# A two-layer transformer block kernel: gate rows stored first, weight casts moved behind the values, maxima of unit 8 later, first MLP weights loaded later, products of ones at the end

**Profiler page.** How to read it: one execution, slowest core, us unless ns; L and a number is a source line. 1 busy time by engine, 2 the same in 40 slices (tenths; PEclk the granted TensorE clock), 3 DMA queues, 4 the chain that set the end, 5 groups by cost and what they waited for, 6 DMA issues and landing times.

```text
span 712.9 us, 14729 instructions
## 1 busy us (share of the span) xinstructions
PE 643.9 (90%) x5630; PEld 567.6 (80%) x5630; DVE 439.1 (62%) x854; ACT 405.2 (57%) x703; POOL 339.4 (48%) x371
## 2 busy tenths in 40 slices
PE   7798779999999998787999987999999999999976
PEld 6675668999998987676887866878787978878866
DVE  4643654757565755666767766677686868564330
ACT  2225366656566656445475765757576675757522
POOL 4305628525252526247082675826547281824433
PEclk8977779999999999899899998999999999999999
DMA  7557965454545466203232543321304132320100
GB/s 212 126 101 177 182 146 123 84 135 85 135 81 139 88 153 134 59 2 100 75 89 73 165 99 111 88 81 44 110 19 118 52 96 56 85 68 10 42 26 17
DMA packets 105643, 67.50 MB, mean 95 GB/s; under 512 B 43575, under 2 KB 101465, under 8 KB 105574
## 3 DMA queue, kind: packets, MB, share of 16 engines
q1 hardware_dynamic: 95182, 53.91, 31.5%
q0 software_dynamic: 5184, 8.00, 4.8%
q10 hardware_dynamic: 5208, 4.65, 2.4%
HBM read 30.27 MB, written 7.11 MB: 52 GB/s over the span
## 4 chain that ended last, share of the span: by engine, by line
PE 37%; DVE 17%; SPq 14%; POOL 11%; DMA 8%; issue 7%; ACT 5%; ACTq 1%; POOLq 0%; DVEq 0%
PE ps L1392 10%; SPq L360 10%; PE ps L1598 8%; PE ps L1618 5%; POOL g_lo L536 3%; DVE mx L1118 3%; PE ps L1508 2%; PE ps L1435 2%; DVE z L1050 2%; SPq L344 2%; POOL qk_row L544 2%; DMA stack<-qk_h 2%; POOL stack L499 2%; DVE rs L1104 2%; DMA gate_a<-gates_scratch 2%
## 5 line engine op out<-in xcount | busy, mean ns | idle before, releaser
L536 POOL TENSOR_TENSOR g_lo<-g_y,g_hi 128x768 fp32r<-128x768 f32 x48 | 88.0, 1842 | 183.7 <-ACT g_hi L793 183.7
L1598 PE MATMUL ps<-hs,w 128*128 128x256 f32 (+1 forms) x1008 | 136.9, 291 | 6.4 <-ACT g_y L788 3.3
L1598 PEld LDWEIGHTS ps<-hs,w 128*128 128x128 f32 (+1 forms) x1008 | 127.2, 193 | 12.7 <-ACT g_y L788 6.1
L769 ACT ACTIVATE prob<-ps 128x1024 f32<-128x1024 f32 x96 | 95.0, 1024 | 39.1 <-PE ps L1542 19.6
L788 ACT ACTIVATE g_y<-ps 128x256 f32<-128x256 f32 x144 | 54.8, 383 | 71.0 <-PE ps L1598 65.9
L1618 PE MATMUL ps<-w,g_hi 128*128 128x288 f32 x576 | 91.8, 302 | 0.0
L1392 PE MATMUL ps<-wqkv,hs 128*128 128x288 f32 (+1 forms) x448 | 76.8, 325 | 8.4 <-ACT qk_row L736 7.1
L1118 DVE TENSOR_REDUCE mx<-ps 128x4 f32<-128x1024 f32 x64 | 75.1, 1220 | 13.7 <-PE ps L1508 13.7
L1618 PEld LDWEIGHTS ps<-w,g_hi 128*128 128x128 f32 x576 | 79.9, 188 | 2.6
L1392 PEld LDWEIGHTS ps<-wqkv,hs 128*128 128x128 f32 (+1 forms) x448 | 68.0, 209 | 12.7 <-ACT qk_row L736 7.5
L521 POOL TENSOR_TENSOR hs<-y,hs 128x512 fp32r<-128x512 f32 x32 | 47.8, 1493 | 37.5 <-DVE hs L1060 37.5
(11 more groups left out here) (144 smaller groups left out, 1193.5 us busy)
## 6 DMA issues: line engine op xcount, KB each, us to landing
stack<-qk_h SPq DMA_DIRECT2D x84, 126.0 KB
stack<-qk_l SPq DMA_DIRECT2D x42, 126.0 KB
stack<-qk_h POOLq DMA_DIRECT2D x40, 126.0 KB, 3.9
w_raw<-in_w SPq DMA_DIRECT2D x6, 432.0 KB, 6.1
stack<-qk_l POOLq DMA_DIRECT2D x20, 126.0 KB, 4.7
xp<-in_x SPq DMA_DIRECT2D x16, 144.0 KB, 4.6
v_scratch<-qk_row SPq DMA_DIRECT2D x16, 144.0 KB, 3.3
v_sb<-v_scratch SPq DMA_DIRECT2D x8, 288.0 KB, 5.7
```

Source lines behind the costliest of these rows:

```text
L536: pool.tensor_tensor(g_lo[:, 3 * j:3 * j + 3, :], g_y[:, (u + j) % 2, :, :], g_hi[:, 3 * j:3 * j + 3, :].bitcast(F32), ALU.subtract).then_ ...
L769: act.activation(prob[:, at:at + 2, :], ps[:, bank:bank + 2, :], ACT.Exp).then_inc(exp_done, 1)
L1598: ins = pe.matmul(ps[:, (W0, W1)[m % 2], 0:TOK], w1[0:rows, b, m * P:(m + 1) * P], hs[0:rows, 1, a, :], start=(n == 0), stop=(n == len(PAS ...
```

**Old kernel.**

- median of 3 runs: 719.05 us
- profiled execution, own time: 714.73 us
- profiled execution, span: 712.9 us
- mean granted clock: 0.943 of full
- TensorE busy: 643.9 us (90%)
- VectorE, ScalarE, GpSimd busy: 62%, 57%, 48%
- chain of waits, largest shares: TensorE 37%, VectorE 17%, SyncE's queue 14%, GpSimd 11%, DMA 8%

**Computes.**

```python
# block 0; ada = silu(c) @ ada_w + ada_b gives shift, scale and gate of attention and of the MLP
x = x + gate_msa * attention(layernorm(x) * (1 + scale_msa) + shift_msa)
x = x + gate_mlp * (gelu(modulated(layernorm(x)) @ fc1_w + fc1_b) @ fc2_w + fc2_b)
# block 1: the same shape with rmsnorm, rmsnorm on q and k for each head, tanh on the gates, tanh-gelu
gate_msa, gate_mlp = jnp.tanh(gate_msa), jnp.tanh(gate_mlp)
q, k = rmsnorm(q), rmsnorm(k)
attn = softmax(q @ k.T * 18 ** -0.5)
```

**Modification.** Five pieces move or are added.

- SyncE stores the gate rows of block 1 early in step 6, not behind the waits for the MLP of unit 4. 
- In step 9 ScalarE converts the three parts of block 1's second MLP weights behind the values (pieces 4 and 5, and the first gelu), not behind pieces 0, 1 and 4.
- The maxima of unit 8 come behind pieces 1, 2, 4 and 6 of step 7, not ahead of piece 0 and behind 1, 3 and 6. Their transpose comes behind piece 10, not 9.
- ScalarE's queue loads block 0's first MLP weights behind the maxima of unit 1 in step 0, not ahead of the pieces.
- TensorE does 10 and 6 products of ones (128x512) in step 16, ahead of the transposes of unit 15 and of its first MLP product. The last output is stored in two halves, each as soon as it is there.

```diff
 def max_after(u, front):
     if layer_of(u) == 1:
+        if u == NB:
+            return (1, 2, 4, 6), 10
         return ((-1, 1, 3, 6), 9) if front else ((-1, 0, 2, 4), 6)
...
             def store_x(u):
-                sp.wait_ge(x_mlp, 2 * u + 2)
-                sp.dma_start(to[u % NB].rearrange("(t p) d -> p t d", p=P), xr[:, u % 2, :, :]).then_inc(stored, 16)
+                rows = to[u % NB].rearrange("(t p) d -> p t d", p=P)
+                if u < NU - 1:
+                    sp.wait_ge(x_mlp, 2 * u + 2)
+                    sp.dma_start(rows, xr[:, u % 2, :, :]).then_inc(stored, 16)
+                else:
+                    for t in range(NT):
+                        sp.wait_ge(x_mlp, 2 * u + t + 1)
+                        sp.dma_start(rows[:, t, :], xr[:, u % 2, t, :]).then_inc(stored, 16)
...
                     stack_tail(X)
+                if n == 6:
+                    store_gates(1)
                 if O == 7:
...
                     load_piece(n)
-                if n == 6:
-                    store_gates(1)
...
-                if n == 0:
-                    load_w1(0)
                 if second:
                     o_copy(S, 3)
...
                         gelu(O, m)
+                        if G == 7 and m == 0:
+                            w2_high(1, 2)
...
-                        if G == 7 and i in (0, 1, 4):
-                            w2_high(1, (0, 1, 4).index(i))
+                        if G == 7 and i >= 4:
+                            w2_high(1, i - 4)
...
                         negate_max(X)
                         max_rows(X)
+                        if n == 0:
+                            load_w1(0)
...
+            def keep_busy(bank, count):
+                for _ in range(count):
+                    pe.matmul(ps[:, bank, :], ones_r[:, :], ones_r[:, :].unsqueeze(1).to_broadcast([P, 4, P]), start=True, stop=True)
...
+                if O == NU - 1:
+                    keep_busy(S0, 10)
                 if is_unit(O):
                     pe.wait_ge(gated_done, 2 * O + 2)
                     transpose_z(O, 1)
...
                 down(7)
+                if O == NU - 1:
+                    keep_busy(S0, 6)
```

More of the change, by code:

```diff
@@ L466, in _ @@
                 step(n)
-            sp.wait_ge(stored, 16 * NU)
+            sp.wait_ge(stored, 16 * (NU + 1))
         @block.gpsimd
@@ L1713, in step @@
                         condition_piece(n, X)
-            def keep_busy(bank, count):
-                for _ in range(count):
-                    pe.matmul(ps[:, bank, :], ones_r[:, :], ones_r[:, :].unsqueeze(1).to_broadcast([P, 4, P]), start=True, stop=True)
             pe.wait_ge(ones_set, 1)
```

**Effect.** Change in run time: -1.5%.

The changed kernel takes 708.11 us (median of 4 runs, 705.32 to 709.92), the kernel before 718.77 us (median of 4). The ratio is 0.9848 with a 95% interval of 0.9807 to 0.9889, so 10.9 us less (8.0 to 13.9). The forecast was 8 us less. A ratio here is an estimate from the single runs and not the quotient of the two medians, and a saving in us that stands behind a ratio is worked out from it; the medians of this pair differ by 10.7 us.

A forecast was written before the change was run, and what follows sets the result against it. It took TensorE's fixed-order list, busy 90% of the span, as the bound, so removed stalls count. Terms summed to 8.8 us; less some lost to next limits, 8 us off 719.05 gave 711.0 us, between 707.5 and 715.3 us.

The forecast's parts named there:

- two terms, together 2.0 us: Gate rows stored first in step 6, put at 1.3 us, and the last store in halves, put at 0.7 us.
- What bounds the kernel: Whole kernel: TensorE is busy 90% of the span in fixed order, so the change is worth the TensorE stalls removed.
- Gate rows first: Step 6: unit 8's first row copies wait 1.30 us for the gate rows; stored first, that wait goes, 1.3 us.
- Maxima of unit 8 behind the row products: Step 7: two row products of 1.1 us each fill TensorE's 3.61 us idle; VectorE's maxima run without gaps, 2.1 us.
- Casts behind the values: Step 9: TensorE's 3.91 us wait behind a weight cast goes; three casts of 0.9 us cost something, 3.2 us net.
- Ones at the end: End: products of ones fill idle gaps, so 52 products take 6.56 us as for unit 14, not 8.05; 1.5 us.
- Store in halves: End of the span: half the data behind the last store saves 0.7 us.
- Later load of the first MLP weights: Frees DMA for unit 1's maxima rows but runs beside the gate load; counted as nothing, 2 us either way.
- The way to a slower kernel: Later load delays step 1's gates by 5 us or more; VectorE and GpSimd set steps 7, 9: 720 us; slower 0.02.

**Why the prediction was right, and where its sizes were off.**

The main cause of the gain is the move of the three weight casts of step 9 behind the values. In the kernel before, ScalarE waited 5.88 us there for the load of the weights, and TensorE stood idle for 3.91 us for the row copy behind the cast. Alone the move made the kernel 5.7 us faster (ratio 0.9920, 0.9887 to 0.9952; 5.3 us between the medians), about half of the 10.9 us. In every trace with the move, step 9 took 43.1 to 43.2 us and step 10 took 41.4 us; in every trace without it they took 48.5 to 49.4 us and 40.0 to 40.2 us.

The forecast was 711.0 us, and its range of 707.5 to 715.3 us held the measured 708.11 us. It was added up from waits of TensorE, 8.8 us in all. Part of the fit is luck: two terms, together 2.0 us, brought nothing that shows, and others brought more than they were put at. Point by point:

- **What bounds the kernel.** It said that TensorE's list, in its fixed order, sets the time, and that each gap of it is worth its length. The first half fits the traces, in which the changed steps lost a gap of TensorE, slow products of it, or both. The second half was too small. With products of ones put into two gaps of the kernel before (3.17 and 3.61 us), and every wait left as it was, the kernel took 712.74 us for 717.61 us. The granted clock was 0.50 behind those gaps before and 1.00 with the ones: 21 products took 5.41 us before and 3.08 us with them. These gaps cost their length and then slow products.
- **Gate rows first: 1.3 us forecast.** The wait went, as the trace shows (the product behind it waits 1.78 us, not 3.17 us). Alone this move measured nothing (ratio 1.0010, 0.9977 to 1.0042): the clock still fell behind the gap that stayed, and again later in step 6. Step 6 took 46.3 to 47.7 us in three traces without the move. With it, it took 46.65 us alone, 46.23 us in the changed kernel without the final ones, and 43.51 and 43.91 us in the changed kernel and in the one with the load of the first MLP weights put back. So the saving of 3.6 us in the changed kernel's trace isn't the wait of 1.3 us, and the share of this move can't be given as one number.
- **Maxima of unit 8 behind the row products: 2.1 us forecast.** Alone the move gave 1.8 us in the times, with an interval that just touches no change (ratio 0.9975, 0.9944 to 1.0006). Step 7 took 41.1 us in its trace, and 41.8 to 43.0 us in three traces with the old order. In the trace of the changed kernel it was 3.7 us shorter than before, because the clock stayed up too; without the final ones the same step took 41.09 us with the clock down.
- **Casts behind the values: 3.2 us forecast.** It counted the gap of 3.91 us, less something for the casts. Step 9 became 5.6 us shorter. The gap is 3.9 us of it; the 29 products right behind it took 5.9 us, and 4.1 us at the full clock, which is the rest, so the casts between the gelus cost next to nothing. And 1.2 us came back in step 10, by a way that the forecast didn't see: GpSimd's low parts of the weights now run while VectorE does small operations, and two of these took 1.83 and 1.75 us where they took 0.20 us, while one of 1.74 us took 0.23 us again. Net it is 4.3 us in the traces. The Trainium skill, page "GPSIMD Engine Reference", section "Specifications", says that GpSimd shares its interfaces to SBUF with VectorE, and that VectorE's instructions contend there in a 2-port performance mode or with two inputs in SBUF. The trace agrees in time: the first stretched operation ended at 442.16 us, within 0.05 us of the end of GpSimd's work. In which mode it ran, no run shows.
- **Ones at the end: 1.5 us forecast.** For the trace that it was read from it held: 52 products took 6.53 us and not 8.05 us. Without the ones the changed kernel took 710.67 us, 2.6 us more, and its 52 products took 7.92 us. But the last stretch of the program varies: 23.9 to 26.3 us in six traces without ones there, 22.6 us in the two with them. So the ones are worth 1.3 to 3.7 us there, 2.5 us in the mean, and the forecast was read from one of the quicker traces. It put the slow products down to gaps like that of 2.62 us; in one trace the 52 products took 6.57 us behind a gap of 2.69 us, so such a gap doesn't decide it alone.
- **Store in halves: 0.7 us forecast.** It brought 0.0 us. From the end of the last addition to the end of the span it was 4.24 us before and 4.24 us after, and 4.20 to 4.25 us in all eight traces. The forecast took that time to go with the bytes. By the Trainium skill, page "DMA: Bandwidth & Descriptors", section "Anatomy of one DMA — SWDGE (gpsimd) path", a DMA has a fixed part of about 2 us and a part of bytes over 436 GB/s. By that page of the Trainium skill, which states it for DMAs that GpSimd issues, half of the 288 KB would be worth an estimated 0.3 us, and even that isn't in the trace.
- **Later load of the first MLP weights: nothing, 2 us either way.** It held. With the load put back the kernel took 707.13 us (ratio 0.9869 to before, where the whole change has 0.9848). The gates of step 1 came between 94.4 and 98.4 us in six traces with the load in its old place, and at 97.4 us in two with the new one, so no effect of it is shown.
- **The way to a slower kernel** (a late gate load in step 1, and VectorE and GpSimd setting the length of steps 7 and 9) didn't come about. VectorE and GpSimd did take something back, but 1.2 us and not all.

So the forecast of 8 us less was low in its terms mainly because it priced gaps by their length; the times alone don't show it, as their interval begins at 8.0 us. Added up from the times, the casts (5.7 us), the maxima (1.8 us) and the ones (2.6 us) make 10.1 us, and the gate rows take 0.7 us off: 9.4 us. That is near the 10.9 us, but each of these has an interval of several us, so it doesn't prove that the pieces add up. What stays open is why the clock fell behind the gaps of 1.8 us in steps 6 and 7 in some executions and not in others: the changed kernel with and without its final ones is the same there, and its 21 products in step 6 took 3.08 us in one trace and 4.78 us in the other.

**What to carry to other kernels.**

Look at the products behind a gap of TensorE as well as at the gap: where their mean is double the usual, closing the gap is worth both. Where the gap can't be closed, products of nothing in it can return the second part, as the ones did for 4.8 us in two gaps. Compare a step with several traces of the same instructions before a saving is put down to one edit. Work that moves off the critical engine must be followed to where it lands; here it landed beside a chain of small VectorE operations and took back 1.2 of 5.6 us.

**What the runs showed of the hardware that wasn't expected.**

- The clock isn't told by the last gap alone, nor by the instructions. Behind a gap of 1.78 us in step 6 it was 1.00 in the changed kernel; it was 0.50 behind one of 1.75 us with only the gate rows moved, and behind one of 1.77 us in the changed kernel without its final ones, which has the same instructions up to there.
- Beside GpSimd's subtraction over 128x864 a VectorE operation of 128x64 elements took 1.83 us instead of 0.20 us and ended with it, and beside the 1.82 us subtraction over 128x768 behind it the next one took 1.75 us.
- With a final store of 144 KB the span ended 4.24 us after the store's data was there, and with one of 288 KB too.
- Traces of the same instructions reached the first landmark between 125.97 and 132.21 us, more than most of the pieces of this change are worth. The lengths of single steps were needed to tell them apart.
